# Moving the second weight's lower-piece subtractions from VectorE to GpSimd

**Profile.** One profiled execution on the slowest core, in us unless ns is written; L12 is line 12 of the kernel. 1 busy time (PEld: TensorE's weight loads), 2 busy tenths in 40 slices (PEclk: granted clock), 3 DMA queues, 4 the chain that ended last, 5 costly groups with the idle time before them and its releaser, 6 DMA issues.

```text
span 695.7 us, 14807 instructions
## 1 busy us (share of the span) xinstructions
PE 564.2 (81%) x4174; PEld 508.8 (73%) x4175; DVE 485.1 (70%) x1581; ACT 292.8 (42%) x685; POOL 182.3 (26%) x153
## 2 busy tenths in 40 slices
PE   2768756756755797999999999989999899999920
PEld 1536345345354697999999999989988899999920
DVE  4958864837885776666676767769679767566657
ACT  3364633635724452333332435355257223242451
POOL 2000070170070364223231313213122123221310
PEclk9958867957987999999999999999999999999975
DMA  8900020090030275222232225356256123232467
GB/s 227 379 32 0 5 104 15 11 345 23 0 115 24 100 199 162 47 45 52 40 53 48 43 53 156 47 152 171 52 151 167 34 48 45 46 46 46 120 174 265
DMA packets 51853, 66.81 MB, mean 96 GB/s; under 512 B 4870, under 2 KB 45292, under 8 KB 51692
## 3 DMA queue, kind: packets, MB, share of 16 engines
q1 hardware_dynamic: 37804, 47.87, 21.5%
q0 software_dynamic: 14016, 18.56, 15.1%
HBM read 38.26 MB, written 28.74 MB: 96 GB/s over the span
## 4 chain that ended last, share of the span: by engine, by line
PE 62%; DVE 13%; issue 8%; ACT 7%; another core or an unknown queue 5%; DMA 2%; DVEq 1%; ACTq 0%; SPq 0%; POOL 0%; POOLq 0%
PE pY L1513 25%; PE pL L1501 23%; PE pP L722 3%; PE pS L739 2%; PE pP L823 2%; ACT xn L569 2%; PE pX L439 2%; DVE z L1640 2%; DMA sum_y<-y,dest 1%; DVE w_lo L188 1%; PE pS L788 1%; ACT xrow L636 1%; ACT probs L602 1%; PE pP L781 1%
## 5 line engine op out<-in xcount | busy, mean ns | idle before, releaser
L1441 ACT ACTIVATE h<-pL,b_now 128x256 f32<-128x256 f32 x272 | 114.4, 472 | 238.7 <-PE pL L1501 237.0
L517 POOL DMA_INDIRECT sum_y<-y,dest x70 | 111.9, 1598 | 299.1 <-DVE y L1559 286.7
L1501 PE MATMUL pL<-xeT_hi,w_lo 128*128 128x256 f32 x544 | 153.2, 282 | 8.6 <-issue 8.6
L1513 PE MATMUL pY<-w_hi,h_lo 128*128 128x256 f32 x544 | 154.1, 283 | 5.8 <-DVE h_lo L1532 5.8
L1501 PE MATMUL pL<-xeT_hi,w_hi 128*128 128x256 f32 x544 | 152.3, 280 | 2.9 <-issue 2.9
L1501 PE MATMUL pL<-xeT_lo,w_hi 128*128 128x256 f32 x544 | 152.3, 280 | 0.5 <-issue 0.5
L1513 PE MATMUL pY<-w_lo,h_hi 128*128 128x256 f32 x544 | 151.0, 278 | 0.2 <-issue 0.2
L1513 PE MATMUL pY<-w_hi,h_hi 128*128 128x256 f32 x544 | 151.0, 278 | 0.0
L1501 PEld LDWEIGHTS pL<-xeT_hi,w_lo 128*128 128x128 f32 x544 | 103.4, 190 | 10.7 <-issue 10.7
L1513 PEld LDWEIGHTS pY<-w_hi,h_lo 128*128 128x128 f32 x544 | 102.4, 188 | 7.1 <-DVE h_lo L1532 7.0
L1501 PEld LDWEIGHTS pL<-xeT_lo,w_hi 128*128 128x128 f32 x544 | 103.6, 190 | 1.8 <-issue 1.8
(11 more groups left out here) (265 smaller groups left out, 843.2 us busy)
## 6 DMA issues: line engine op xcount, KB each, us to landing
w_stage<-w SPq DMA_DIRECT2D x16, 1024.0 KB
xt<-sorted_x SPq DMA_DIRECT2D x38, 260.0 KB
sum_y<-fill SPq DMA_DIRECT2D x1, 4352.0 KB, 19.6
w_stage<-sum_y SPq DMA_DIRECT2D x8, 512.0 KB, 8.0
out<-z SPq DMA_DIRECT2D x8, 512.0 KB, 3.0
x_all<-x SPq DMA_DIRECT2D x3, 1024.0 KB, 8.3
sorted_x<-fill SPq DMA_DIRECT2D x8, 260.0 KB
sum_y<-y,dest POOLq DMA_INDIRECT x70
```

Source lines behind the costliest of these rows:

```text
L517: pool.indirect_dma_start(out=sum_y, out_offset=bass.IndirectOffsetOnAxis(ap=to[:, i:i + 1], axis=0), in_=rows[:, i, :], in_offset=None, c ...
L1441: a = act.activation(h[:, c, :], pL[:, bk, i * TM:(i + 1) * TM], ACT.Gelu, bias=b1_now[par][:, c:c + 1])
L1501: mm = pe.matmul(pL[:, bk, i * TM:(i + 1) * TM], w[:, 0, col], x[:, k, :], start=(k == 0 and w is lo), stop=(k == KC - 1 and x is xeT_lo))
L1513: mm = pe.matmul(pY[:, i, 0:D], s[:, c, rows], w[:, 1, c * D:(c + 1) * D], start=(c == 0 and s is h_lo), stop=(c == FC - 1 and w is lo))
```

**Timings so far.**

| | before |
|---|---|
| median of 3 runs | 696.91 us (695.99 to 701.23) |
| the profiled execution | 697.66 us, its span 695.7 us |
| TensorE (PE) busy | 564.2 us, 81% of the span |
| VectorE (DVE) busy | 485.1 us, 70% |
| ScalarE (ACT) busy | 292.8 us, 42% |
| GpSimd (POOL) busy | 182.3 us, 26% |
| all 64 subtractions for `w_lo`, VectorE | 42.2 us, mean 686 ns |
| chain that ended last | PE 62%, DVE 13%, issue 8%, ACT 7% |

**Task.**

```python
logits = flat @ gate_w + gate_b
topv, topi = lax.top_k(logits, TOP_K)                      # TOP_K = 2 of E = 8
topw = jax.nn.softmax(topv.astype(jnp.float32), axis=-1).astype(x.dtype)
routing = jnp.zeros_like(logits).at[jnp.arange(T)[:, None], topi].set(topw)

def body(acc, params):
    W1e, b1e, W2e, b2e, we = params
    h = jax.nn.gelu(flat @ W1e + b1e, approximate=False)   # 256 -> 1024
    out = h @ W2e + b2e                                    # 1024 -> 256
    return (acc + out * we[:, None], None)
```

**Modification.** The four subtractions of the next expert's second weight are taken out of VectorE's first tile of an expert and put on GpSimd, ahead of the two scatters of the same tile. The waits stay the same: for the weight's load and, piece by piece, for ScalarE's high piece. GpSimd comes to them once the scatters of the tile before have landed. Where an expert has no tile, GpSimd does the same; VectorE keeps the subtractions of the first weight.

```diff
-        def low_piece(dve, e, par, i, q):
+        def low_piece(eng, e, par, i, q):
 
             piece = slice(q * WQ, (q + 1) * WQ)
-            dve.wait_ge(w_hi_ready[i], e * SPLITS + q + 1)
-            low = dve.tensor_tensor(w_lo[par][:, i, piece], w_stage[par][:, i, piece],
+            eng.wait_ge(w_hi_ready[i], e * SPLITS + q + 1)
+            low = eng.tensor_tensor(w_lo[par][:, i, piece], w_stage[par][:, i, piece],
                                     w_hi[par][:, i, piece].bitcast(F32), ALU.subtract)
             if q == SPLITS - 1:
                 low.then_inc(w_split[i], 1)
@@ GpSimd
+            def second_low(e, pair, par):
+                if not is_last(e):
+                    pool.wait_ge(weights_in[1 - par][1], (pair + par + 1) * 16)
+                    for q in range(SPLITS):
+                        low_piece(pool, e + 1, 1 - par, 1, q)
+
             def first(e, who, then, pair, par, g):
+
+                second_low(e, pair, par)
                 tile(e, who, par, g)
 
-            over_tiles(pool, None, first, None, tile)
+            def none(e, then, pair, par, base):
+
+                second_low(e, pair, par)
+
+            over_tiles(pool, None, first, none, tile)
@@ VectorE
                 for i in range(TM // P):
-                    if not is_last(e):
-                        if i == 0:
-                            dve.wait_ge(weights_in[1 - par][1], (pair + par + 1) * 16)
-                        low_piece(dve, e + 1, 1 - par, 1, i)
                     take_rows(who, g, i)
-                if not is_last(e):
-                    for q in range(2, SPLITS):
-                        low_piece(dve, e + 1, 1 - par, 1, q)
 
             def none(e, then, pair, par, base):
                 if not is_last(e):
-                    for i in range(2):
-                        dve.wait_ge(weights_in[1 - par][i], (pair + par + 1) * 16)
-                        for q in range(SPLITS):
-                            low_piece(dve, e + 1, 1 - par, i, q)
+                    dve.wait_ge(weights_in[1 - par][0], (pair + par + 1) * 16)
+                    for q in range(SPLITS):
+                        low_piece(dve, e + 1, 1 - par, 0, q)
```

**Outcome.** Slower: a run takes 1.4% more time than it did.

The changed kernel took 707.09 us (median of 4 runs, 706.67 to 710.31) against 697.42 us before: a ratio of 1.014, 95% interval 1.0089 to 1.0191. It is slower by about 9.7 us. The profiled execution took 706.67 us, with a span of 704.9 us.

What follows compares the result with a forecast made beforehand. TensorE was taken to bind most of the expert phase, the chain through VectorE the one-tile experts. GpSimd's 4.8 us hold less 2.5 us, over five experts, gave 11.5 us; half, 5.6 us, was counted: 702.5 us, range 694 to 711.

Steps and rivals of the forecast that it cites:

- the worst case: In the tight stretches, VectorE waits for every GpSimd subtraction: 2.3 us for each of five experts, 11.5 us at worst.
- within 1%: Whole kernel: time changes by no more than 1% either way; chance 0.52.
- slower by over 1%: Whole kernel: time rises by more than 1%; chance 0.43.
- At most 3 us to win: One-tile experts, 452.5 to 474.5 us: relieving VectorE wins at most 3 us, of TensorE's 5.8 us waiting for h_lo.
- engines that overlap freely: The other outcome: GpSimd and VectorE do not hinder each other, stalls go, nothing is added, and the time is 694 us.
- A subtraction takes 1.2 us: GpSimd's moved subtraction, three streams: bounded by 0.6 and 1.8 us from a 512-column fill of 0.60 us, estimated 1.2 us.
- If VectorE waits for every GpSimd subtraction: One-tile experts: four subtractions hold VectorE 4.8 us, less 2.5 us; 2.3 us for each of five experts, half counted.
- 2.5 us that come back: VectorE's time saved per expert by losing four subtractions, two of them 1.28 us; credited against the 4.8 us hold.
- Ahead of splits that TensorE needs: GpSimd's four subtractions, 4.8 us, start as ScalarE's high pieces come (from 460.78 us), while VectorE still splits h.
- the tight stretches: Stretches among one-tile experts, as 452.5 to 474.5 us, where the chain runs through VectorE; five experts counted, 2.3 us each.

**Why the prediction was right on the whole, and what it missed.**

**The main cause.** The changed kernel is slower mainly because GpSimd's subtractions hold VectorE, and TensorE then waits for VectorE's splits of h. Between 250 and 560 us 17.5 us were added to VectorE's instructions, as much as the 17 us that were taken away, and TensorE's waiting for `h_lo` rose from 5.8 to 11.0 us (11.5 us in a second trace of the changed kernel). Two runs show the hold by itself. With the moved pieces cut to 16 columns and four subtractions of full size put behind the scatters, where they delay nothing, the kernel took 734.31 us, and a subtraction of 0.69 us lasted 6.54 us. With the row tag freed of its wait, a cast of two numbers per partition was held for 4.82 us, and the kernel stayed at 709.51 us.

The second cause is smaller: the scatters stand behind the pieces, VectorE waited 15.2 us instead of 0.3 us for their landing, and TensorE 4.4 us instead of none for the next rows. With a comparable delay made by an empty loop, VectorE not held, TensorE waited 6.4 us for rows but only 3.5 us for `h_lo`, and the ratio was 1.003, against 0.995 without the delay and 1.014 in the changed kernel. In shares of 697 us: 3.2 us won by freeing VectorE, about 5 us lost by delay, and about 8 us left over for the hold. This last share is a difference, so that the three add up to the measured 10 us proves nothing; with the 1.0195 that the changed kernel showed on another chip it would be 11 us. The split is approximate, since the loop did not delay each scatter as the pieces do, and a longer loop cost far more (1.0227).

Both causes are paid for in part through TensorE's clock. Behind its waits the granted clock was at 1.2 instead of 2.4 GHz in four short stretches instead of two, an estimated 3 of the 9.2 us.

**The time.** 702.5 us were predicted, with a range of 694 to 711 (the worst case that its terms give is 708.4 us; no term stands behind 711); 707.1 us were measured. The direction was right; the loss was 9.7 us where 5.6 us were expected, and "within 1%" had been held a little likelier (0.52) than "slower by over 1%" (0.43), which came.

**"At most 3 us to win."** Right. With GpSimd's arithmetic cut to 16 columns the kernel took 694.15 us, ratio 0.9954: 3.2 us. It was also the prediction's figure for engines that overlap freely; here it came because GpSimd had almost no arithmetic left, and with the full subtractions the engines did not overlap freely.

**"A subtraction takes 1.2 us" on GpSimd.** Nearly right: 1.34 us in the median, 1258 to 1795 ns; four took 5.0 to 6.0 us and not 4.8 us. The Trainium skill's "GPSIMD Engine Reference", section 3.1, has 4497 ns for 2048 columns, from which 1.1 us was estimated; the trace has 1.34 us and decides.

**"If VectorE waits for every GpSimd subtraction."** The mechanism is right, though it was read from a single cast of 0.56 us. The sum on it was 4.8 us held in an expert, less 2.5 us that come back, in five experts 11.5 us at worst, of which half was counted. Half was a fair size for the hold on VectorE: 17.5 us over seven experts are 2.5 us each. The step that failed is the 2.5 us that come back. In five experts they are 12.5 us, though the prediction itself had allowed 3 us to win at most, and 3.2 us were measured. Against this, not all of the hold reached TensorE: of 17.5 us on VectorE, 5.2 us came up as longer waiting for `h_lo`. These errors and the parts left out (below) go in opposite directions, so that the forecast came out within its range is in part luck.

How long one hold is was not foreseen either. In the first expert a cast waited to the end of all four subtractions (3.43 us, and 5.49 us in the second trace); in the other six VectorE's instructions got in between GpSimd's, and single ones lasted up to 1.65 us.

**"Ahead of splits that TensorE needs."** In part wrong. GpSimd did not start when ScalarE's pieces came; in the one-tile expert it started at 471.32 us, 6.4 us after ScalarE's first piece at 464.88 us, since the last scatters had first to land (about 467.2 us in the chain of waits) and its branches took 4 us more. What it held was the weighing of y, the next expert's first subtractions and, at times, the splits. TensorE's waits for `h_lo` at three places among the one-tile experts went from about 0.82 us each to 0.94, 2.04 and 1.86 us.

**What was left out.** The chain through GpSimd itself: pieces, scatter, landing, tag, load of the next rows, TensorE. And the place: the five experts in the tight stretches were counted, but 3.4 of the 9.2 us came up in the first expert, which has many tiles. There TensorE stood 2.31, 1.52 and 2.08 us, where before it had stood 4.2 us in five short waits, and one stretch more at the lower clock came with it. The first of these three came before GpSimd's first subtraction, by a landing at 264.9 us that was late already; with GpSimd's subtractions cut to 16 columns TensorE stood 1.72 us at the same place, and with the empty loop of 12 turns added 2.28 us, so GpSimd's arithmetic is not what makes it. What does, the changed order or the changed code of the program, was not tried. TensorE's clock was left out as well.

**Whether it matters that GpSimd reads.** The Trainium skill, "SBUF — State Buffer", section "Who interferes with whom", says that GpSimd and VectorE lock a shared pair of ports for whole instructions, that a VectorE operation with two SBUF inputs contends only with a GpSimd operation that reads, and one in a two-port mode, which casts can take, with any. The traces agree: with GpSimd filling tiles instead of subtracting, `h_lo` kept 693 ns and the casts of h rose from 447 to 534 ns; with subtractions `w_lo` on VectorE rose from 686 to 817 ns. In time no difference is shown: with fills of the same length the ratio was 1.0141, with subtractions on the same chip 1.0195, with overlapping intervals, and the kernel with fills had 3.0 us of another wait in it.

**What to carry to other kernels.**

Before elementwise work is moved from VectorE to GpSimd, count it twice: as time on GpSimd, and as time in which VectorE can be held, from part of one GpSimd instruction up to the whole run of them. If GpSimd also sends the data that others wait for, ask what stands behind the moved work in its queue, down to the landing. Credit the relieved engine only with what its relief is worth to the engine that binds. And test the worth of the relief by itself: cutting the moved work to a few columns showed 3.2 us to win, before any place for it was sought.

**What the runs showed of the hardware that was not expected.**

- A VectorE instruction can wait for a whole run of GpSimd instructions: holds of 3.43 us (a 128x512 cast), 4.82 us (a 128x2 cast) and 6.54 us (a 128x512 subtraction) each ended within 0.6 us of the last of four GpSimd subtractions of 5.0 to 5.5 us together. It need not: in six of the changed kernel's seven groups VectorE's instructions ran in between, at most 1.65 us long where one was recorded by itself. What decides between the two is open.
- A wait of TensorE can cost again after it has ended: behind waits of 2.31, 2.08, 2.04 and 2.75 us the granted clock was 0.50 for some 3.4 us, in which TensorE made 15 to 19 matmuls instead of 31.
- An empty loop on GpSimd, one semaphore increment a turn, took 0.30 us a turn, so 12 turns cost as much as nearly three subtractions of 128x512.
- Between the landing of a tile's last scatter (about 467.2 us) and GpSimd's first instruction for the next expert (471.32 us) lay 4 us of branches and loop turns of about 0.24 us, in which no work was done.
